# A graph layer with a feed-forward block: node stages ahead of row statistics in the slots of the first seven tiles

**Profile.** How to read it: one execution, slowest core, us unless ns; L and a number is a source line. 1 busy time by engine, 2 the same in 40 slices (tenths; PEclk the granted TensorE clock), 3 DMA queues, 4 the chain that set the end, 5 groups by cost and what they waited for, 6 DMA issues and landing times.

```text
span 2181.9 us, 47866 instructions
## 1 busy us (share of the span) xinstructions
PE 1890.6 (87%) x13215; PEld 1775.5 (81%) x13215; DVE 1271.2 (58%) x5985; ACT 627.9 (29%) x2112; POOL 1585.0 (73%) x1671
## 2 busy tenths in 40 slices
PE   2777998889998988899998988889898999898988
PEld 2766988888888887888888888888887888888887
DVE  7867665565555555565655555555655555555555
ACT  4344432222222222222222222222222222222223
POOL 7644677777777777777777777777777777777771
PEclk9977998988888889888888889898989889889889
DMA  9863444444444444444444444443444444444441
GB/s 352 269 195 116 117 125 126 119 125 119 126 118 127 125 119 126 118 126 119 125 120 125 120 125 125 119 126 118 127 118 126 120 125 126 119 125 119 127 118 50
DMA packets 150517, 287.57 MB, mean 132 GB/s; under 512 B 32048, under 2 KB 96048, under 8 KB 150480
## 3 DMA queue, kind: packets, MB, share of 16 engines
q0 software_dynamic: 79728, 217.82, 34.5%
q1 hardware_dynamic: 48864, 47.31, 6.8%
q10 hardware_dynamic: 21888, 22.02, 3.1%
HBM read 261.33 MB, written 25.69 MB: 132 GB/s over the span
## 4 chain that ended last, share of the span: by engine, by line
POOL 59%; issue 21%; PE 10%; DVE 4%; DMA 2%; ACT 2%; POOLq 1%; DVEq 0%; ACTq 0%; SPq 0%
POOL rows L284 59%; PE p_agg L594 4%; DVE bst L364 2%; ACT agg L482 1%; PE p_C L723 1%; DMA rows<-xn,idx 1%; PE p_B L717 1%; PE p_A L868 1%; DMA agg<-in_x 1%; POOLq L237 1%; DVE sel L577 1%; DMA xn<-agg 1%; PE p_A L865 1%; PE p_E L765 0%; PE p_F L642 0%
## 5 line engine op out<-in xcount | busy, mean ns | idle before, releaser
L284 POOL DMA_INDIRECT rows<-xn,idx x1525 | 1453.6, 953 | 471.1 <-issue 460.2
L594 PEld LDWEIGHTS p_agg<-sel,rows 128*128 128x128 f32 x6644 | 870.3, 213 | 259.2 <-issue 113.3
L594 PE MATMUL p_agg<-sel,rows 128*128 128x64 f32 x6644 | 893.8, 297 | 211.8 <-DMA rows<-xn,idx 94.4
L577 DVE TENSOR_SCALAR sel<-iota_f,relc,wc 128x64 f32<-128x64 f32 x1502 | 370.6, 334 | 17.3 <-issue 0.2
L874 DVE TENSOR_TENSOR y<-p_A,agg 128x256 f32<-128x256 f32 x98 | 41.6, 424 | 323.4 <-PE p_A L868 323.4
L723 PE MATMUL p_C<-xn2T,wpk 128*128 128x128 f32 x1568 | 214.1, 296 | 0.0
L723 PEld LDWEIGHTS p_C<-xn2T,wpk 128*128 128x128 f32 x1568 | 206.9, 213 | 0.0
L731 DVE TENSOR_TENSOR glog<-p_B,wpk 128x4 f32<-128x4 f32 x98 | 15.9, 162 | 314.4 <-PE p_B L717 314.4
L740 ACT ACTIVATE gex<-glog,gmax 128x4 f32<-128x4 f32 x98 | 29.2, 298 | 496.8 <-DVE gmax L735 496.7
L284 POOL DMA_INDIRECT rows<-in_x,src_i x119 | 112.9, 949 | 65.8 <-issue 33.8
L752 ACT ACTIVATE e1T<-p_C,wpk 128x128 f32<-128x128 f32 x392 | 112.0, 368 | 61.1 <-PE p_C L723 61.1
(11 more groups left out here) (112 smaller groups left out, 2177.3 us busy)
## 6 DMA issues: line engine op xcount, KB each, us to landing
rows<-xn,idx POOLq DMA_INDIRECT x1525
xn<-agg ACTq DMA_DIRECT2D x14, 896.0 KB, 5.6
xnt<-xn SPq DMA_DIRECT2D x98, 128.0 KB
xt<-in_x SPq DMA_DIRECT2D x98, 128.0 KB
out<-y SPq DMA_DIRECT2D x98, 128.0 KB
agg<-in_x ACTq DMA_DIRECT2D x10, 896.0 KB, 8.9
agg<-in_x SPq DMA_DIRECT2D x4, 896.0 KB, 11.8
rows<-in_x,src_i POOLq DMA_INDIRECT x119
```

The source lines that it names most:

```text
L284: nc.gpsimd.indirect_dma_start(rows[:, st.par, k, :], None, table, bass.IndirectOffsetOnAxis(at, 0)).then_inc(rows_landed[b], 16)
L577: last = nc.vector.tensor_scalar(sel[:, g, n, :], iota_f[:], edge_node_of(st, g, k), edge_weight_of(st, g, k), ALU.is_equal, ALU.mult)
L594: last = nc.tensor.matmul(bank_[:, c * WIN:(c + 1) * WIN], rows[:, st.par, K0[g] + k, c * P:(c + 1) * P], sel[:, g, k, :], start=(k == 0), ...
```

**Starting point.**

| | before |
|---|---|
| time, median of 3 runs | 2190.58 us (2190.18 to 2193.03) |
| profiled execution, its own time | 2183.76 us |
| its span | 2181.9 us |
| GpSimd busy | 1585.0 us (73%) in 1671 instructions |
| TensorE matmul busy | 1890.6 us (87%) |
| DVE busy | 1271.2 us (58%) |
| ACT busy | 627.9 us (29%) |
| share of the chain that ended last | GpSimd 59%, issue 21%, TensorE 10%, DVE 4%, ACT 2% |
| granted clock from 120 to 180 us | 0.73 of full speed |

**Reference program.**

```python
def layernorm(x): return (x - mean(x)) / sqrt(var(x) + 1e-5)

# x: 12500 x 256 f32; 212500 edges sorted by dst, about 17 per node
xn  = layernorm(x)
agg = segment_sum(edge_weight[:, None] * xn[src], dst, 12500)
h   = relu(((1 + eps) * xn + agg) @ w1 + b1) @ w2 + b2
x2  = x + h
z   = layernorm(x2)
shared = relu(relu(z @ sW1 + sb1) @ sW2 + sb2) @ sW3 + sb3
gates  = softmax(z @ gW + gb)                     # 4 experts, the best 2 kept
topw   = softmax(top2(gates))
each expert e: relu(relu(z @ eW1[e] + eb1[e]) @ eW2[e] + eb2[e]) @ eW3[e] + eb3[e]
out = x2 + shared + sum over the kept experts of topw[e] * expert[e]
```

**Change tried.** In the unrolled slots of the first tiles the statistics no longer come first. On DVE the slot begins with the copy of indices and the addition of the sums; `raw_part` comes after the second norm (slot 0), before the gate's maximum (slot 1) and after the addition of `b2` (slot 2). On ACT `raw_act` comes after `a_inv2`, after `a_xn2T` and after `a_a1`. Inside `raw_act` the scaling and store of the chunk before come ahead of the inverse root of the present batch. The instructions themselves stay the same.

```diff
         def raw_act(act, n):
+            if batch(n - 1) and batch(n - 1).chunk is not None:
+                chunk_norm(act, batch(n - 1))
             if batch(n):
                 batch_inv0(act, batch(n))
-            if batch(n - 1) and batch(n - 1).chunk is not None:
-                chunk_norm(act, batch(n - 1))
...
+            def early(act, t, g):
+                if isinstance(t.n, int):
+                    raw_act(act, t.n * GROUPS + g + FIRST + 2)
+
             def slot(t, g):                       # ACT
...
-                    raw_act(act, J + FIRST + 2)
...
                 if g == 0:
                     node(a_inv2, act, t, 2)
+                    early(act, t, g)
                     node(a_topwT, act, t, 3)
                     node(a_h2T, act, t, 3)
                 if g == 1:
                     node(a_xn2T, act, t, 2)
+                    early(act, t, g)
                     node(a_first, act, t, 2)
                 if g == 2:
                     node(a_gex2, act, t, 2)
                     node(a_a1, act, t, 1)
+                    early(act, t, g)
                     node(a_s2, act, t, 2)
                     node(a_h2, act, t, 2)
...
+            def early(dve, J):
+                if isinstance(J, int) and J + 1 < RAWG:
+                    raw_part(dve, J + FIRST + 2)
+
             def slot(t, g):                       # DVE
                 J, b = t.group(g)
-                if isinstance(J, int) and J + 1 < RAWG:
-                    raw_part(dve, J + FIRST + 2)
-                if isinstance(J, int) and J == 1:
-                    centre_dve(dve)
                 edge(edge_select, dve, t, g, -1)
                 edge(sources_ahead, dve, t, g, 0)
                 edge(edge_add, dve, t, g, 1)
                 if g == 0:
                     node(d_x2, dve, t, 2)
                     node(d_xn2, dve, t, 2)
+                    early(dve, J)
                     node(d_y, dve, t, 3)
                 if g == 1:
+                    early(dve, J)
+                    if isinstance(J, int) and J == 1:
+                        centre_dve(dve)
                     node(d_gmax, dve, t, 2)
                 if g == 2:
...
                     node(d_xb, dve, t, 1)
+                    early(dve, J)
                     node(d_gtop, dve, t, 2)
                     node(d_h2b, dve, t, 2)
```

**Forecast.** GpSimd was taken to bound the kernel until its gathers run freely at about 223 us. Gain 10.5 us, minus 7.9 us in slot 0, plus 3 us for indices: about 5.5 us less, 2185 us, range 2177 to 2191 us.

**Effect.** New time over old: 1.0042, so close to no change.

| | before | after |
|---|---|---|
| time, median | 2188.81 us (11 runs, 2184.34 to 2197.05) | 2200.42 us (11 runs, 2194.74 to 2205.82) |
| ratio to before, 95% interval | | 1.0042 [1.0032, 1.0052] |
| profiled execution, its span | 2181.9 us | 2198.6 us |

The kernel became slower by 0.42% (9 us by the ratio; the medians are 11.6 us apart), where 5.5 us less had been forecast. The two profiled executions lie further apart than the ratio (16.7 us): before the last gather they are 12.0 us apart (its start is at 2139.69 and 2151.71 us), and the rest is in the tail behind it, which took 42 us in the profile before and in one other, and 45 to 47 us in the rest. So positions in the first 260 us are compared here, and not spans.

What follows compares the result with a forecast made beforehand.

Steps and rivals of the forecast that it cites:

- The time is set by the moment at which GpSimd's gathers run freely: From about 223 us nothing holds GpSimd back, so the change is worth what it moves that moment.
- Slot 0 loses 7.9 us: TensorE waits for topwT behind later scalings and the root: 2.3 us in each of tiles 3 to 5, 1 us in tile 6.
- Slots 1 and 2 gain 10.5 us over tiles 1 to 5: xn2T copy, softmax and a1 come earlier: 2.5 us each in tiles 2 to 4, 2 in tile 1, 1 in tile 5.
- Index copies ahead of the selections bring 3 us: The gather at 222.84 us needs indices from DVE, whose copy now precedes selections of about 3 us.
- The last store of xn some 3 us earlier: The last store of xn, which GpSimd once waits 13.05 us for, comes some 3 us earlier and allows the gain.
- The strongest way to no gain, 2192 us: TensorE at clock 0.73 bounds slots 1 and 2, returning 1 us a tile; slot 0's loss stays. No separate chance given.

**Why the prediction was wrong.**

**The main cause.** topwT is the transposed matrix of expert weights; TensorE makes it, ACT copies it, and TensorE takes the copy for the last product of a tile. In slot 0 of tiles 3 to 5 the change puts ACT's seven scalings and an inverse root ahead of that copy, and these now also start later, since DVE refines their factors only after x2 and xn2; in tile 6, where no scalings are left, the root alone waits 3.99 us for DVE in front of it. TensorE stands until the copy is there: its waits for it rose from 11.9 us to 20.8 us between 60 and 260 us. With ACT's copies of topwT and of its neighbour h2T alone moved ahead of the scalings and the root, these waits fell to 1.9 us and the kernel took 2176.97 us, 0.9953 of the kernel before [0.9934, 0.9972], where the change as it was made gave 1.0042: this one order is worth 0.9%, some 19 us. With slot 0 alone left as before and all the rest changed, the kernel took 2179.43 us (0.9958).

The Trainium skill, Perfetto Trace Analysis, section "Tensor Engine Instruction (MATMUL, LD_WEIGHTS)", says that ACT, DVE and GpSimd execute strictly in the order of their queue. The trace agrees for ACT: in slot 0 of tile 5 topw was transposed at 190.7 us, and the copy of 0.24 us that takes it began at 196.77 us, behind the scalings and the root; moved ahead of them, it began at 178.47 us, where the transpose that feeds it had started at 178.01 us.

Point by point:

- *The time is set by the moment at which GpSimd's gathers run freely.* Right. Its waits other than issue were 56.3 us before and 67.1 us after, 10.8 us more for 9 us in the time; with topwT early they were 40.5 us, 15.8 us fewer than before, for 10 us in the time, so the waits give the direction and not the exact size.
- *Slot 0 loses 7.9 us,* because topwT comes later. The direction and the mechanism were right, the size too small: it lost 2.9, 3.0, 2.9 and 1.7 us in tiles 3 to 6, 10.5 us in all. What the forecast saw as a price to pay was also avoidable: the statistics of slot 0 in their old position, with the scalings ahead of the root, made slot 0 10.0 us long in tile 4, against 11.4 before and 14.4 after, and that kernel took 2179.43 us. With topwT early slot 0 took 8.6 to 8.9 us, some 9.5 us less than before over the four tiles.
- *Slots 1 and 2 gain 10.5 us over tiles 1 to 5.* This is the step that failed. In tiles 3 and 4 they gained 1.8 and 3.5 us, close to the 2.5 us each of the forecast. Up to the end of tile 2 the kernel was 2.6 us behind where 4.5 us of gain had been counted, and in tile 5 it lost 2.7 us where 1 us of gain had been counted. Up to the end of tile 5 these gains and losses sum to zero instead of 10.5 us; another 4.7 us went in tile 6. Even with topwT early, which took the loss out of slot 0, the same sum was 3.5 us.
- *What was left out of that sum.* First, the statistics also make the next group's selection matrices, so TensorE's sums waited for them in 8 places, 24.3 us, where before no matmul waited for one. These waits did not set most of the time: with slot 2 alone put back they fell to 6.9 us, and the kernel still took 2195.76 us (1.0039). Second, the losses in tiles 5 and 6 stand where TensorE worked at its lower level of 1.2 GHz: it had stood for 5.27 and 5.04 us in slot 0 of tile 5, the granted clock was 0.54 and 0.66 in the stretches from 180 to 240 us (0.80 and 0.94 before), and the 24 matmuls of a group took 5.22 us at 200.21 us where they take 2.79 us at full clock (at 246.13 us). Slots 1 and 2 of tile 5 took 18.4 us so; in the four other kernels, each with a part of the change, whose clock was 0.75 to 0.88 from 180 to 210 us they took 15.1 to 16.2 us, and 18.3 us in the one where it was 0.67. The Trainium skill, TensorE: Matmul & The Clock Gate, section "What's actually happening", gives the same two levels, and the lower for an idle engine, and the trace agrees: behind the wait of 5.04 us the granted clock was 0.50 from 195 to 205 us, and it was 1.00 from 210 to 217 us. The low clock is not the main cause: with slot 2 put back it rose to 0.75 and 0.83, and the kernel stayed slow, at 1.0039 against 1.0042. These two ratios leave room for some 5 us, so a smaller share of it is not excluded.
- *Index copies ahead of the selections bring 3 us.* Nearly right: they brought 2.1 us. Before, the copy began 2.46 us behind the end of slot 0 of tile 6 (221.77 and 219.31 us), after 0.34 us (230.25 and 229.91 us), so the gather came 8.5 us late where the slot's end was 10.6 us late. In both kernels the gather began 1.1 us behind the start of this copy, though the profile before puts it down to TensorE. A second wait for indices, 2.34 us in the next slot, took it back.
- *The last store of xn some 3 us earlier.* This missed too: the gather that waits for it began 6.2 us later. It did not set the time, as GpSimd waited another 9.3 us behind it.
- *The strongest way to no gain, 2192 us.* By its own terms, 5 us back in slots 1 and 2 of five tiles, 7.9 us lost and 3 us for the indices, it comes to no change, and without the indices to 2.9 us more; the 1.5 us that it states follow from neither. It named the right place, slot 0's loss with a poor gain elsewhere at a low clock, but saw in it only 1.5 us of the 9 us that came.

Where the losses before the end of tile 2 come from was not isolated. In that stretch the six profiled kernels other than the one before reached the end of slot 2 of tile 2 between 116.4 and 119.2 us, the one that changed ACT's order alone too (116.67 us), and each was profiled once; the profiled execution of the kernel before took 2183.76 us, 5 us under its median, so part of the difference may be scatter.

**What to carry to other kernels.**

When work is moved "to the middle" of a slot on an engine that executes in order, list what stands behind the new place, and ask who waits for it: here a copy of 0.24 us that TensorE stood for was left behind 3.5 us of scalings. Count also when the moved work can start: its inputs moved too, so the block in front of the copy began later and not only stood in front. And judge each moved piece by a kernel with that piece alone put back: of the two waits that the trace showed, the longer one, 24 us for selections, gave back nothing that could be told from noise when its slot was restored, and the shorter one, 21 us for topwT, gave back some 19 us when the copy was moved.

**What the runs showed of the hardware.**

With the addition of the sums first in the slot, DVE idled before it without waiting for another engine: 8.5 us in 12 places between 60 and 260 us after, and 0.2 us in one place before. The source has a read of a register from memory just ahead of the addition (line L609), which the statistics stood in front of before; that this read is the idle time is likely and not shown. The row after:

```profile
DVE agg L613 <- issue: 8.5, 12, 1.3
```

With topwT early it was still 6.4 us in 9 places, with slots 1 and 2 alone moved 6.3 us in 10, and with slots 0 and 1 alone moved 4.2 us in 9; no run separates what it costs.
